# Values products of two key tiles in one block, in a two-layer transformer kernel

**Profiler page.** The page is one execution under the profiler, slowest core; times in us unless marked ns, Lnnn a source line. Parts: engine busy times, 40 slices in busy tenths (PEclk is TensorE's granted clock), DMA queues, the critical chain, the costliest instruction groups (busy, mean ns, idle before and its releaser), DMA issues.

```text
span 533.9 us, 9562 instructions
## 1 busy us (share of the span) xinstructions
PE 506.1 (95%) x3298; PEld 389.4 (73%) x3298; DVE 356.1 (67%) x971; ACT 330.4 (62%) x575; POOL 268.2 (50%) x309
## 2 busy tenths in 40 slices
PE   7889999999998999999999999989999998799997
PEld 7757655765654478888888888867777776468886
DVE  3697777777787467757666555887777768526542
ACT  4227687777768765554567364267777775766641
POOL 7165444323333145667797787453553213336781
PEclk9979999999999999999999999999999999999999
DMA  8300000000111012323322223200000000011331
GB/s 262 129 1 1 2 11 0 2 1 1 30 31 29 2 60 67 109 64 108 98 90 90 90 64 100 75 0 2 1 2 1 1 2 0 2 31 60 88 99 39
DMA packets 10414, 24.69 MB, mean 46 GB/s; under 512 B 1664, under 2 KB 3200, under 8 KB 10368
## 3 DMA queue, kind: packets, MB, share of 16 engines
q1 hardware_dynamic: 10368, 24.10, 14.5%
HBM read 23.04 MB, written 1.05 MB: 45 GB/s over the span
## 4 chain that ended last, share of the span: by engine, by line
PE 82%; DVE 8%; ACT 4%; issue 3%; POOL 2%; DMA 0%; POOLq 0%; DVEq 0%; ACTq 0%
PE psum L430 15%; PE psum L432 15%; PE psum L431 15%; PE psum L560 10%; PE psum L594 9%; PE psum L573 9%; PE psum L496 5%; DVE maxes L928 2%; PE psum L436 2%; PE psum L756 2%; ACT probsT L1307 2%; PE psum L548 1%; ACT normed L1254 1%; DVE masked_scores L933 1%; DVE xT_lo L869 1%
## 5 line engine op out<-in xcount | busy, mean ns | idle before, releaser
L1307 ACT ACTIVATE probsT<-psum 128x512 f32<-128x512 f32 (+1 forms) x216 | 122.9, 583 | 64.0 <-PE psum L573 62.0
L1493 POOL TENSOR_TENSOR we_lo<-stage_w,we_hi 128x768 fp32r<-128x768 f32 x46 | 85.4, 1856 | 66.4 <-ACT we_hi L1376 66.1
L928 DVE TENSOR_REDUCE maxes<-psum 128x1 f32<-128x512 f32 x128 | 85.8, 686 | 32.9 <-PE psum L560 31.8
L560 PE MATMUL psum<-kT,qT 128*128 128x512 f32 (+3 forms) x256 | 96.2, 407 | 6.9 <-DVE maxes L928 3.5
L573 PE MATMUL psum<-qT,kT 128*128 128x512 f32 (+3 forms) x256 | 89.7, 385 | 1.6 <-ACT probsT L1307 1.3
L560 PEld LDWEIGHTS psum<-kT,qT 128*128 128x128 f32 x256 | 45.3, 191 | 40.0 <-DVE maxes L928 24.7
L933 DVE CUSTOM_DVE_ANT_0 masked_scores<-psum,causal_mask 128x512 f32<-128x512 f32 (+3 forms) x128 | 58.7, 488 | 23.4 <-PE psum L560 23.1
L430 PE MATMUL psum<-xT_hi,we_hi 128*128 128x512 f32 x184 | 73.9, 402 | 0.0
L432 PE MATMUL psum<-xT_hi,we_lo 128*128 128x512 f32 x184 | 72.8, 396 | 0.0
L431 PE MATMUL psum<-xT_lo,we_hi 128*128 128x512 f32 x184 | 72.6, 395 | 0.0
L1586 POOL TENSOR_TENSOR h_lo<-probsT,h_hi 128x512 fp32r<-128x512 f32 x46 | 60.7, 1319 | 18.6 <-ACT h_hi L1399 18.6
(11 more groups left out here) (185 smaller groups left out, 1053.1 us busy)
## 6 DMA issues: line engine op xcount, KB each, us to landing
stage_w<-in_stream_w SPq DMA_DIRECT2D x46, 384.0 KB, 3.0
stage_qkv<-in_wqkv SPq DMA_DIRECT2D x2, 768.0 KB, 6.8
resid<-in_x SPq DMA_DIRECT2D x2, 512.0 KB, 5.7
out<-resid SPq DMA_DIRECT2D x8, 128.0 KB, 2.7
b_qkv<-in_bqkv SPq DMA_DIRECT2D x2, 384.0 KB, 5.6
stage_wo<-in_wo SPq DMA_DIRECT2D x2, 256.0 KB, 6.9
b_o<-in_bo SPq DMA_DIRECT2D x2, 128.0 KB, 5.6
rope_tables<-in_rope SPq DMA_DIRECT2D x1, 256.0 KB, 8.3
```

The costliest lines, as they stand in the source:

```text
L560: mm = pe.matmul(PS[:, BANK_S1[bank], column:column + keys], QT[g % 2][:, h // 2, qt * P:(qt + 1) * P], KT[g % 2][:, h, 0:keys], start=Tru ...
L928: dve.tensor_reduce(MX[g % 2][:, h, qt:qt + 1], got, AX.X, ALU.max).then_inc(s1_reduced, 1)
L1307: act.activation(PT[:, first:first + n, q0:SEQ], got, ACT.Exp, scale=SCALE).then_inc(exp_done, 1)
L1493: pool.tensor_tensor(WE[n % WRING][1][:, :], stage_w[n % 2][:, :], WE[n % WRING][0][:, :].bitcast(F32), ALU.subtract).then_inc(we_lo, 1)
```

**Timings so far.**

| what | value |
|---|---|
| median of 3 runs | 535.21 us (533.08 to 535.34) |
| profiled execution, own time | 535.66 us |
| its span | 533.9 us |
| TensorE busy, of the span | 506.1 us (95%) |
| VectorE, ScalarE, GpSimd busy | 356.1, 330.4, 268.2 us |
| chain that ended last | TensorE 82%, VectorE 8%, ScalarE 4%, issue 3%, GpSimd 2% |
| 75 to 90 us (layer 0's attention): busy of 15 us | TensorE 14.91, VectorE 10.98, ScalarE 11.14, GpSimd 5.99; granted clock 1.00 |
| 410 to 425 us (layer 1's attention): busy of 15 us | TensorE 14.97, VectorE 11.90, ScalarE 11.69, GpSimd 4.74; granted clock 1.00 |

**Computes.**

```python
qkv = x @ w_qkv + b_qkv
q, k, v = jnp.split(qkv, 3, axis=-1)          # each to (b, heads, t, d)
scores = jnp.einsum('bhqd,bhkd->bhqk', q, k) * d ** (-0.5)
scores = jnp.where(causal, scores, -inf)
attn = jax.nn.softmax(scores, axis=-1)
out = jnp.einsum('bhqk,bhkd->bhqd', attn, v)
return out.transpose(0, 2, 1, 3).reshape(b, t, h * d) @ w_proj + b_proj
```

**Modification.** Each step now has two blocks of values products, of two key tiles one behind the other: key tiles 0 and 1 behind place 10 (layer 1: 11), key tiles 2 and 3 at place 2 of the next step, or at the end of the last step. The probability ring grows from 8 to 12 slots, and slots are numbered through the steps of a layer. The room comes from `masked_scores`, whose two tiles now lie in the staging tile of the projection weights; the logits of the router and the feed-forward's `SG` and `HF` take other slots of the ring. ScalarE splits q and k into high and low parts at places 8 and 10 instead of 7 and 9.

```diff
-VALUES_AT = ((6, 9, 13), (7, 11, 15))
+VALUES_AT = (10, 11)
 FIRST_TURN = 14
-SPLIT_AT = (7, 9)
+SPLIT_AT = (8, 10)
...
-        masked = sb("masked_scores", [P, 2, SEQ])
...
-        NRING = 8
+        NRING = 12
...
-        SG = [PT[:, s, :] for s in range(2)]
-        HF = [PT[:, 2 + s, :] for s in range(2)]
+        SG = [PT[:, 2 * HPG + s, :] for s in range(2)]
+        HF = [PT[:, 2 * HPG + 2 + s, :] for s in range(2)]
...
-        LT = masked[0:EXPERTS, :, :]
+        masked = [stage_qkv[:, k, 0:SEQ] for k in range(2)]
+        LT = PT[0:EXPERTS, 0:BATCH, :]
...
+        def probs_at(g, u):
+            return (16 * (g % GROUPS) + u) % NRING
...
-            def values(g, kt):
-                q0 = P * kt if g >= GROUPS else 0
-                pe.wait_ge(exp_done, run_of(g, 4 * kt + 3)[0] + 1)
+            def values(g, pair):
+                pe.wait_ge(exp_done, run_of(g, 8 * pair + 7)[0] + 1)
                 if g >= GROUPS:
-                    pe.wait_ge(probs_masked, 4 * (g - GROUPS) + kt + 1)
-                if kt == 0:
+                    pe.wait_ge(probs_masked, 4 * (g - GROUPS) + 2 * pair + 2)
+                if pair == 0:
                     need(pe, o_taken, g)
                     pe.wait_ge(v_stacked, g + 1)
-                for h in range(HPG):
+                for kt, h in itertools.product((2 * pair, 2 * pair + 1), range(HPG)):
+                    q0 = P * kt if g >= GROUPS else 0
                     mm = pe.matmul(PS[32 * h:32 * h + 32, BANK_O, q0:SEQ], VS[g % 2][:, kt, h, :],
-                                   PT[:, (4 * kt + h) % NRING, q0:SEQ], start=(kt == 0),
+                                   PT[:, probs_at(g, 4 * kt + h), q0:SEQ], start=(kt == 0),
                                    stop=(kt == TPB - 1), skip_group_check=True)
-                mm.then_inc(pv_done, 1)
+                mm.then_inc(pv_done, 2)
...
                     if has_o and u == 2:
-                        values(m - 1, TPB - 1)
+                        values(m - 1, 1)
...
-                    if has_c and u in VALUES_AT[layer]:
-                        values(m, VALUES_AT[layer].index(u))
+                    if has_c and u == VALUES_AT[layer]:
+                        values(m, 0)
...
                 if c == GROUPS - 1:
-                    values(m, TPB - 1)
+                    values(m, 1)
...
-                    act.wait_ge(pv_done, 4 * GROUPS * (n // FFN_FROM + 1) - 1)
+                    act.wait_ge(pv_done, 4 * GROUPS * (n // FFN_FROM + 1) - 2)
```

More of the change, by code:

```diff
@@ L12 @@
 from contextlib import ExitStack
+import itertools
 import math
@@ L932, in reduce @@
                     dve.wait_ge(s1_reduced, 16 * g + u - 1)
-                    dve.tensor_tensor_reduce(out=masked[:, u % 2, 0:keys], in0=got,
+                    dve.tensor_tensor_reduce(out=masked[u % 2][:, 0:keys], in0=got,
                                              in1=MASK[:, SEQ - keys:SEQ], scale=1.0, scalar=NEG,
@@ L1303, in exponentials @@
                 turn, run = run_of(g, u)
-                n, first = len(run), run[0] % NRING
+                n, first = len(run), probs_at(g, run[0])
                 act.wait_ge(s2_ready, 16 * g + run[-1] + 1)
@@ L1533, in mask_probs @@
                 pool.wait_ge(exp_done, run_of(m, 4 * kt + 3)[0] + 1)
-                own = PT[:, 4 * kt % NRING:4 * kt % NRING + HPG, P * kt:P * (kt + 1)]
+                first = probs_at(m, 4 * kt)
+                own = PT[:, first:first + HPG, P * kt:P * (kt + 1)]
                 pool.affine_select(out=own, in_=own, compare_op=ALU.is_ge, fill=0.0, base=0,
```

**Effect.** New time over old: 1.0151, so slower.

The changed kernel takes 543.18 us in the median (540.33 to 543.89, 4 runs) against 534.50 us (533.08 to 535.34) of the kernel before on the same chip: 1.0151 times as long, 95% interval 1.0125 to 1.0178. That is 8 to 9 us slower; 529.0 us had been forecast. The granted clock differs from run to run and takes part in this: the changed kernel's run at a mean of 0.990 took 540.33 us, those at 0.981 took 543.79 and 543.89 us. Runs of the kernel before at 0.990, taken beside the experiments, took 533.79 to 534.01 us, so at an equal clock the change costs some 6.4 us.

A forecast was written before the change was run, and what follows sets the result against it. TensorE was taken to bound the attention stages (busy 14.91 of 15 us). 535.2 us less 10.3 for boundaries plus 4.0 for waits gave 528.9, predicted as 529.0 us, range 524.0 to 535.0.

The forecast's parts named there:

- A boundary costs 0.32 us, 32 of them 10.3 us.: On TensorE in the attention stages: joining values blocks removes 16 boundaries a layer at about 0.32 us, saving 10.3 us.
- The waits give back 4 us over both layers.: Without blocks at places 6 and 9, TensorE waits 0.9 us a step, partly made up beside the projections; 4 us taken.
- VectorE is what TensorE waits for.: Over some four places, VectorE takes a score tile in 0.69 us, TensorE makes a pair in 0.46; waits up to 0.23 each.
- The later splits cost nothing.: The splits of q and k one place later have slack and were put at zero.
- The slower side, 538 us.: VectorE waits recur in all 16 steps, blocks behind place 10 starve it 0.5 us each: 13 us net; slower 0.13.

**Why the prediction was wrong: the saved boundaries were real, the waits behind them were about four times as long as allowed for.**

**The main cause.** Four blocks of values products a step had stood between score tiles, where ScalarE and VectorE need longer for a tile (0.60 and 0.69 us) than TensorE needs for a pair of them (0.46 us). TensorE did the values in time that it would have waited. With the blocks gathered into two, the tiles at the emptied places are paced by the other engines, and TensorE waits, most of all for ScalarE in layer 1: its exponentials and casts of the transposed keys hold 15.6% of the chain from 370 to 450 us, where the kernel before has neither among its lines of 0.8% and more. The number that shows it: 6.6 us of useless transposes, added at the place that the first block had left, lengthened the changed kernel by 0.7 us only (543.88 against 543.18), and the ten steps in the middle of the layers by 0.13 us. (The 6.6 us are an estimate, 16 times the 0.41 us that four such transposes take.) And cutting ScalarE's two casts there from 512 to 64 columns made the changed kernel 4.6 us faster (538.56 us), while the kernel before stayed where it was (0.9991 times, 0.9974 to 1.0008). A smaller part is the clock: at an equal granted clock of 0.990 the change costs some 6.4 us (540.33 against 533.79 to 534.01), not the 8.7 between the medians.

**Step by step.**

- *A boundary costs 0.32 us, 32 of them 10.3 us.* A boundary is one block of values products entered and left. The size is borne out where it can be read: a pair of 512-column blocks took 1.86 us from start to start instead of twice 1.00, and each block entered and left costs 0.19 us more, together 0.33 us (32 times 0.32 is 10.2, not 10.3, which changes nothing here). It even arrived in one place: with only the first two key tiles joined, five steps in the middle of layer 0 took 93.81 us, with four single blocks and all else alike 95.65. But TensorE's work is not its time: elsewhere it spent waiting what it saved.
- *The waits give back 4 us over both layers.* This is the step that failed. Ten steps in the middle of the layers should have become 6.6 us shorter by the boundaries and became 4.1 us longer. By difference they lost 10.7 us, 1.1 us a step; over 16 steps that rate gives 17 us, by estimate, against the 4 taken. The forecast had seen the stretch and VectorE's 0.69 us, and its own 0.9 us a step is 14 us over 16 steps; it took 4 because later work would make the rest up, for which it had no row, and that did not happen.
- *VectorE is what TensorE waits for.* Only half right. In layer 0, from 60 to 130 us ScalarE went from none of the chain to 8.5% (exponentials 6.0%, casts 2.5%), VectorE went from 4.9% to 4.0%. In the places where the blocks had been, ScalarE has two casts of 0.58 us among its exponentials. It is the engine with the next deadline that counts there, and its busy time over the whole stretch (50.56 of 70 us) doesn't show that. In layer 1 it is ScalarE by far, as said above. With the casts short, in layer 0 VectorE rises to 7.0%: there is a second limit close behind the first.
- *The later splits cost nothing.* Wrong, both ways: with four single blocks, the new ring and the later splits the kernel takes 538.05 us, 1.0059 times the kernel before (1.0035 to 1.0083), as TensorE waits three times in layer 1, 2.5 us together and up to 1.06 us, at the transposes of place 14 for GpSimd's low part of k. With the pairs the later splits help: undone, 545.93 us, since ScalarE then meets the split before GpSimd has rotated q and k and holds up the exponentials.
- *The slower side, 538 us.* It had the right mechanism, on VectorE alone, and less than the time. It lacked the ends of the layers: in the last step no scores of a next group follow, and the last block of layer 0 is 0.86 us longer. The last steps were 2.71 and 1.63 us longer. Much of that is the clock. Of the first, 1.7 us is one block at a granted clock of 0.51. In the second, the clock was at its lower level for 6.6 us instead of 3.4; with ScalarE's casts and VectorE's maxima shortened in both kernels neither clock fell in that step, and it took 10.86 us against 10.66.

**Which pair.** The first pair alone, with the ring and the splits of the change, takes 537.20 us, a little less than the 538.05 of four single blocks: in the middle steps it saves 1.84 us in layer 0 and loses 0.16 in layer 1. The second pair alone takes 541.87 us. Its profiled execution and that of the single blocks ran at the same mean clock of 0.987, with spans of 540.0 and 537.9 us. Of these 2.1 us the ten middle steps lost 2.1 (0.87 in layer 0, 1.27 in layer 1), the last steps of the two layers 1.5, and the stretch before the middle steps of layer 0 gave 1.4 back.

**What stays open.** With ScalarE's casts and VectorE's maxima both shortened, five steps of layer 0 still were no shorter than those of the kernel before with the same edits (92.77 against 92.58 us). The exponentials are back in the chain there, but no run took them away, so that they alone hold the rest is not shown. Which wait loses the second pair's saving in each layer is not shown. The 10.7 us are not all of one kind either: four single blocks with the new ring and the later splits already lost 3.0 us in the same ten steps, of which waits for GpSimd hold 1.8 us; no run had the ring without the splits and with single blocks. Before the clock fell at 174.5 us TensorE had been busy 2.23 of 3.00 us; the kernel before had 2.32 of 3.00 in the same stretch and kept its clock, so why it fell can't be said. The kernel with the added transposes lost its clock at the same place; the one with ScalarE's casts cut did not.

**The busy share misled.** TensorE was busy 69.34 of 70 us from 60 to 130 us before and 67.56 after, both of which look full, and yet there was room for 0.4 us of added work in every step. The Trainium skill's page "Perfetto Trace Analysis", section "Identifying the Most-Contended Engine", says that TensorE's matmul busy share is not a good measure of how close one is to roofline, the most that the engine could do. The trace agrees, with 97% busy and the added work absorbed. The distances between starts of score tiles (0.57 and 0.73 us where 0.23 was usual) show it.

**What to carry to other kernels.**

Work that stands between tiles paced by another engine may already be free: before gathering it to save its fixed cost, add up, place by place, what each engine has to do between two such tiles, and take the slowest. An average busy share says nothing of that. To learn whether an engine waits in a stretch, put work there that nothing reads: if the time doesn't grow, the engine had waited. And compare runs at an equal granted clock before a difference of a few us is put down to a change.

**What the runs showed of the hardware that was not expected.**

Matmul rows overlap (rows of 0.39 us started 0.23 us apart), and a TensorE at 97% busy took some 0.4 us of transposes a step with no delay at the tile that waited for ScalarE (124.45 against 124.47 us). Changing between plain fp32 blocks of 32 columns of weights and the score matmuls cost a fixed time in these traces: 0.08 us on the way in, 0.11 us on the way out, and 0.14 us more for two blocks apart (2.00 us) than for two in one (1.86 us). And runs of the same kernel lay up to 3.6 us apart with their mean granted clock (540.33 us at 0.990, 543.79 and 543.89 at 0.981).
